# Feed-forwards over pairs of token tiles in seven block products, and the recurrent block in a phase of its own

**Trace summary.** One profiled execution on the slowest core, in us unless ns is written; L12 is line 12 of the kernel. 1 busy time (PEld: TensorE's weight loads), 2 busy tenths in 40 slices (PEclk: granted clock), 3 DMA queues, 4 the chain that ended last, 5 costly groups with the idle time before them and its releaser, 6 DMA issues.

```text
span 4925.8 us, 64171 instructions; the slowest of 8 cores (4917.3 to 4925.8 us)
## 1 busy us (share of the span) xinstructions
PE 4723.7 (96%) x21600; PEld 2123.6 (43%) x21600; DVE 2466.2 (50%) x4578; ACT 1736.3 (35%) x2768; POOL 14.4 (0%) x30
## 2 busy tenths in 40 slices
PE   6999969999999999999999999999999999999979
PEld 2444424444444444444444444444444444444434
DVE  4345446463555545446454454635456454464542
ACT  2242323433343333423434234333433334234332
POOL 0000000000000000000000000000000000000000
PEclk9999979999999999999999999999999999999989
DMA  9763342322323242142321323222242421422232
GB/s 220 173 153 121 103 154 103 120 103 92 114 86 138 85 143 84 64 154 95 128 103 52 137 103 120 103 98 108 85 147 79 150 85 54 154 103 103 103 137 86
DMA packets 78366, 559.95 MB, mean 114 GB/s; under 512 B 9440, under 2 KB 9440, under 8 KB 10464
## 3 DMA queue, kind: packets, MB, share of 16 engines
q1 hardware_dynamic: 74304, 528.57, 29.6%
q0 software_dynamic: 3744, 27.26, 3.6%
HBM read 522.24 MB, written 60.82 MB: 118 GB/s over the span
## 4 chain that ended last, share of the span: by engine, by line
PE 88%; issue 4%; DVE 3%; ACT 3%; DMA 1%; DVEq 0%; SPq 0%; ACTq 0%; POOLq 0%
PE ps L298 88%; ACT sf_t L383 2%; DVE si_t L560 1%; DVE hh_t L571 1%; DVE gg_t L576 1%; ACT hb_t L439 1%; PE ps L283 0%; DMA wslot<-wo_s 0%; DMA wslot<-w 0%; ACT L383 0%; DVE x_t L650 0%; DVE sf_t L524 0%; ACT q_t L397 0%; DVEq L63 0%; ACT q_t L394 0%
## 5 line engine op out<-in xcount | busy, mean ns | idle before, releaser
L298 PE MATMUL ps<-xn_t,wslot 128*128 128x512 bf16 x10240 | 2241.3, 380 | 27.8 <-DVE xn_t L550 16.5
L298 PE MATMUL ps<-hb_t,wslot 128*128 128x512 bf16 x8192 | 1836.5, 384 | 73.4 <-ACT hb_t L439 73.4
L298 PEld LDWEIGHTS ps<-xn_t,wslot 128*128 128x128 bf16 x10240 | 1002.9, 98 | 1246.1 <-issue 45.7
L439 ACT ACTIVATE hb_t<-ps,b_t 128x512 bf16<-128x512 f32 x1024 | 699.4, 685 | 1832.0 <-PE ps L298 1831.6
L650 DVE SCALAR_TENSOR_TENSOR x_t<-ps,x_t 128x512 f32<-128x512 f32 x1024 | 690.3, 686 | 1241.5 <-PE ps L298 1241.3
L298 PEld LDWEIGHTS ps<-hb_t,wslot 128*128 128x128 bf16 x8192 | 808.8, 99 | 1073.2 <-issue 132.8
L298 PE MATMUL ps<-xc_t,wslot 128*128 128x512 bf16 x2048 | 444.6, 379 | 0.0
L532 DVE TENSOR_TENSOR sf_t<-sf_t 128x512 f32<-128x512 f32 (+1 forms) x336 | 232.4, 692 | 171.1 <-ACT sf_t L360 141.3
L599 DVE SCALAR_TENSOR_TENSOR xc_t<-xa_t,wcf_t,xc_t 128x512 bf16<-128x512 bf16 x384 | 288.4, 751 | 41.0 <-DVE xc_t L599 0.5
L298 PEld LDWEIGHTS ps<-xc_t,wslot 128*128 128x128 bf16 x2048 | 200.5, 98 | 241.5
L298 PE MATMUL ps<-gg_t,wslot 128*128 128x512 bf16 x1024 | 231.0, 387 | 43.6 <-DMA wslot<-wo_s 40.3
(11 more groups left out here) (49 smaller groups left out, 1228.4 us busy)
## 6 DMA issues: line engine op xcount, KB each, us to landing
wslot<-w_s SPq DMA_DIRECT2D x264, 1024.0 KB, 8.4
wslot<-win_s SPq DMA_DIRECT2D x60, 1024.0 KB, 7.2
wslot<-wg_s SPq DMA_DIRECT2D x60, 1024.0 KB, 7.2
xout<-x_t SPq DMA_DIRECT2D x32, 1024.0 KB, 4.0
x_t<-x SPq DMA_DIRECT2D x30, 1024.0 KB, 9.1
wslot<-wo_s SPq DMA_DIRECT2D x30, 1024.0 KB, 13.0
wslot<-w POOLq DMA_DIRECT2D x16, 1024.0 KB, 25.2
w_s<-wslot SPq DMA_DIRECT2D x16, 1024.0 KB, 25.7
```

Of the source, the lines that this page charges most:

```text
L298: ins = e.matmul(ps[b][:], slots[it % NSLOT][:, o:o + P], rhs[:, k, :], start=(k == 0), stop=(k == KC - 1), skip_group_check=True)
L439: ins = e.activation(hb_t[hb_of[s]][:, c, :], ps[bank[i, 0, c]][:], AF.Relu, bias=b1_t[:, bi:bi + 1])
```

**Old kernel.**

| what | before |
|---|---|
| time, median of 3 | 4927.57 us (4927.35 to 4927.69) |
| the profiled execution | 4927.34 us, span of its slowest core 4925.8 us |
| PE (TensorE) busy | 4723.7 us, 96%, 21,600 matmuls |
| DVE (VectorE) busy | 2466.2 us, 50% |
| ACT (ScalarE) busy | 1736.3 us, 35% |
| POOL (GpSimd) busy | 14.4 us |
| DMA | 559.95 MB, mean 114 GB/s |
| the chain that ended last | PE 88%, issue 4%, DVE 3%, ACT 3%, DMA 1% |
| one DVE sum of 128x512 in fp32 | 685 to 692 ns |

**Reference program.**

```python
def hawk(x):                                  # width 1024, sequences of 2048 tokens
    gate, xa = split(x @ w_in.T)              # 1024 -> 2 * 1024
    xc = causal_conv(xa, w_conv, 4 taps) + b_conv          # per channel
    forget, inp = split(xc @ w_gates.T + b_gates)
    alpha = exp(-8 * softplus(forget_base) * sigmoid(forget))
    u = sqrt(1 - alpha**2 + 1e-6) * sigmoid(inp) * xc
    h = scan(h = alpha * h + u)               # along the tokens
    return (gelu(gate) * h) @ w_out.T

def ffn(x):                                   # 1024 -> 4096 -> 1024
    return relu(x @ w1 + b1) @ w2 + b2

x = x + 0.5 * ffn(layernorm(x))
x = x + hawk(layernorm(x))
x = x + 0.5 * ffn(layernorm(x))
```

**Modification.** The feed-forward is done for a pair of tiles at a time. Each product of a pair is cut into 2x2 blocks and made in seven block products in place of eight (the Winograd form of Strassen's scheme): the operands of the second to seventh product are blocks or sums of blocks of x and of the weights, and the products are added in PSUM, on VectorE and on ScalarE. The weight sums are made once, in the first pair, on GpSimd, cast by ScalarE and VectorE, and stored; later pairs stream 32 slots of 28 blocks each from there. The kernel has three phases: all first feed-forwards, hawk for all tiles, all second feed-forwards; x goes to memory and back between them. In hawk the convolution is four matmuls with diagonal matrices for a chunk, and the elementwise part of tile t-1 runs beside the projections of tile t.

In `pe_order`, x and g are the two halves of the input projection, v the convolution, F and I the gates, o the output projection. The diff, cut to its core:

```diff
+P1, P2, P3, P4, P5, P6, P7 = 1, 2, 3, 4, 5, 6, 7
+RAW_POS = {P2: 0, P1: 1, P7: 2, P6: 3, P4: 4, P5: 5, P3: 6}
...
+def groups(first, kind, hf):
+    base, n = (8 * hf, 8) if kind == "u" else (0, 4)
+    step = 1 if first else 2
+    return [tuple(range(base + i, base + i + step)) for i in range(0, n, step)]
+def sequence(gs):
+    out = []
+    for gi, g in enumerate(gs):
+        if gi == 0:
+            out += [(gi, m, P2) for m in g]
+        for prod in (P1, P7, P6, P4, P5):
+            out += [(gi, m, prod) for m in g]
+        if gi + 1 < len(gs):
+            out += [(gi + 1, m, P2) for m in gs[gi + 1]]
+        out += [(gi, m, P3) for m in g]
+    return out
+STAGES = (("u", 0), ("d", 0), ("u", 1), ("d", 1))
...
+def pe_order():
+    yield ("stat", 0)
+    yield ("stat", 1)
+    for f in (0, 1):
+        if f == 1:
+            for t in range(NT + 1):
+                if t < NT:
+                    yield ("x", t, 0)
+                    yield ("x", t, 1)
+                    for c in range(2, KC):
+                        yield ("x", t, c)
+                        yield ("v", t, c - 2)
+                    for c in range(KC):
+                        yield ("g", t, c)
+                        if c < 2:
+                            yield ("v", t, KC - 2 + c)
+                    for c in range(KC):
+                        yield ("F", t, c)
+                        yield ("I", t, c)
+                    if t == 0:
+                        yield ("stat", 18)
+                if t:
+                    for c in range(KC):
+                        yield ("o", t - 1, c)
+                        if c == 2 and t < NT:
+                            yield ("stat", 18 + t)
+        for p in range(NPAIR):
+            first = (f, p) == (0, 0)
+            for kind, hf in STAGES:
+                gs = groups(first, kind, hf)
+                n = 0
+                for gi, m, prod in sequence(gs):
+                    yield ("ffn", f, p, kind, hf, m, prod)
+                    n += 1
+                    if norms_beside(f, p) and not first:
+                        if (kind, hf, n) == ("d", 0, 18):
+                            yield ("stat", norms_beside(f, p)[0])
+                        if (kind, hf, n) == ("u", 1, 18):
+                            yield ("stat", norms_beside(f, p)[1])
+            if first:
+                yield ("stat", 2)
+                yield ("stat", 3)
...
+    bank, before = {}, {}
+    held = {}
+    nx = {}
+    order = list(pe_order())
+    ring = 0
+    cnt = 0
+    for u in order:
+        if u[0] == "stat":
+            continue
+        if u[0] == "ffn":
+            m, prod = u[1:6], u[6]
+            if m not in nx:
+                nx[m] = cnt
+                cnt += 1
+            b = nx[m] % 4 if prod in (P1, P6, P5, P3) else 4 + nx[m] % 2
+        else:
+            b = ring % 6
+            ring += 1
+        bank[u] = b
+        before[u] = held.get(b)
+        held[b] = u
...
+    def operand(u, k):
+        f, p, kind, hf, m, prod = u
+        n = 32 * f + 2 * p
+        if kind == "u":
+            b = xb[p % 2]
+            if prod == P1:
+                return b[:, k, 0:TS], ("xn", n, k // 2)
+            if prod == P2:
+                return b[:, k + 4, 0:TS], ("xn", n, 2 + k // 2)
+            if prod == P3:
+                return b[:, k + 4, TS:PT], ("xn", n + 1, 2 + k // 2)
+            i = {P5: 0, P6: 1, P7: 2, P4: 3}[prod]
+            return tx[:, i, k, :], ("tx", f, p, i, k // 2)
+        j = 8 * hf + k
+        i = {P1: 0, P3: 1, P2: 2, P7: 3, P5: 4, P6: 5, P4: 6}[prod]
+        ev = ("relu", f, p, j) if i < 3 else ("hx", f, p, j, i)
+        return hh8[:, k, i, :], ev
...
+        def product(key):
+            u = key[1:]
+            f, p, kind, hf, m, prod = u
+            nk = 4 if kind == "u" else 8
+            if before[key] is not None:
+                w.wait_ge("taken", *before[key])
+            for k in range(nk):
+                rhs, ev = operand(u, k)
+                w.wait_ge(*ev)
+                r, col = place(u, k)
+                w.wait_ge("w", r, prod) if (f, p) == (0, 0) else w.wait_ge("w", r)
+                ins = e.matmul(ps[bank[key]][:], wsl[r % NW][:, col:col + P], rhs,
+                               start=(k == 0 and prod in (P1, P2, P7)), stop=(k == nk - 1),
+                               skip_group_check=True)
+            ins.then_inc(S.sig("unit", *key), 1)
...
+            for kk in range(4):
+                o = (c * 4 + kk) * P
+                ins = e.matmul(ps[bank[key]][:], wd_t[:, o:o + P], xa_t[n % NXA][:, 1 + kk:1 + kk + TS],
+                               start=(kk == 0), stop=(kk == 3), skip_group_check=True)
...
+        def evict(f, p, kind, hf, m, prod):
+            key = ("ffn", f, p, kind, hf, m, prod)
+            n = nx[key[1:6]] % 2
+            w.wait_ge("unit", *key)
+            src = ps[bank[key]][:]
+            if prod == P3:
+                w.wait_ge("cin", "all")
+                ins = e.activation(hh8[:, m % 8, 3, :], src, AF.Relu, bias=b1_t[:, 2 * m:2 * m + 1])
+            else:
+                dst = {P2: t2_t, P7: p7_t, P6: u2_t}[prod]
+                prior = by_count.get(nx[key[1:6]] - 2)
+                if prior is not None and prior[2] == "u":
+                    w.wait_ge("sum3", *prior, {P2: P1, P7: P5, P6: P4}[prod])
+                ins = e.activation(dst[:, n, :], src, AF.Copy)
+            ins.then_inc(S.sig("act", "ev", *key), 1)
+            S.also("taken", *key)
+            S.also("copied", *key)
+        def up(f, p, hf, beside):
+            first = (f, p) == (0, 0)
+            gs = groups(first, "u", hf)
+            for gi, m, prod in sequence(gs):
+                if prod in (P2, P7, P6, P3):
+                    evict(f, p, "u", hf, m, prod)
+                if prod == P3 and m == gs[gi][-1]:
+                    beside(gi)
...
+        def root_of(t, c):
+            k = c % 2
+            w.wait_ge("alpha", t, c)
+            if c >= 2:
+                w.wait_ge("u", t, c - 2)
+            elif t:
+                w.wait_ge("u", t - 1, KC - 2 + c)
+            e.activation(q_t[:, k, :], sf_t[:, c, :], AF.Square).then_inc(S.sig("act", "as", t, c), 1)
+            w.wait_ge("act", "as", t, c)
+            w.wait_ge("cst", "one6")
+            e.activation(q_t[:, k, :], q_t[:, k, :], AF.Sqrt, scale=-1.0,
+                         bias=one6_t[:, 0:1]).then_inc(S.sig("act", "beta", t, c), 1)
+            S.also("beta", t, c)
+            if c:
+                carry(t, c - 1)
+        def carry(t, c):
+            w.wait_ge("h", t, c)
+            e.activation(hc_t[:, c:c + 1], hs_t[:, c % 2, TS - 1:TS], AF.Copy).then_inc(
+                S.sig("act", "hc", t, c), 1)
+            S.also("hc", t, c)
...
+        def hawk(t):
+            if t < NT:
                 for c in range(KC):
+                    key = ("x", t, c)
+                    n = t * KC + c
+                    w.wait_ge("unit", *key)
+                    if n >= NXA:
+                        pt, pc = divmod(n - NXA, KC)
+                        w.wait_ge("unit", "v", pt, pc)
+                        w.wait_ge("tail", pt, pc)
+                    e.activation(xa_t[n % NXA][:, 4:4 + TS], ps[bank[key]][:], AF.Copy).then_inc(
+                        S.sig("act", "xa", t, c), 1)
+                    S.also("taken", *key)
+                    S.also("xa", t, c)
+                    if t:
+                        exp_of(t - 1, c)
+                    if c >= 2:
+                        xc_evict(t, c - 2)
+                xc_evict(t, KC - 2)
+                xc_evict(t, KC - 1)
+            else:
                 for c in range(KC):
+                    exp_of(t - 1, c)
+            if t:
+                for c in range(KC):
+                    root_of(t - 1, c)
+                carry(t - 1, KC - 1)
+            if t == NT:
+                return
+            for c in range(KC):
+                key = ("g", t, c)
+                w.wait_ge("unit", *key)
+                if t >= 2:
+                    w.wait_ge("unit", "o", t - 2, KC - 1)
+                e.activation(gg_t[t % 2][:, c, :], ps[bank[key]][:], AF.Gelu).then_inc(
+                    S.sig("act", "gg", t, c), 1)
+                S.also("taken", *key)
+                S.also("gg", t, c)
+            for c in range(KC):
+                for kind, dst in (("F", sf_t), ("I", si_t)):
+                    key = (kind, t, c)
+                    w.wait_ge("unit", *key)
+                    if t:
+                        w.wait_ge("h", t - 1, c)
+                    o = (0 if kind == "F" else KC) + c
+                    e.activation(dst[:, c, :], ps[bank[key]][:], AF.Sigmoid,
+                                 bias=bg_t[:, o:o + 1]).then_inc(S.sig("act", kind, t, c), 1)
+                    S.also("taken", *key)
+                cast_square(18 + t, c)
+            stat_a(18 + t)
+            stat_b(18 + t)
...
+        def operand_sums(f, p):
```

(228 more changed lines are left out.)

1216 lines of the change are left out of this document (617 added, 599 removed).

**Effect.** The kernel now needs 4.4% more time.

The changed kernel takes 5,140.07 and 5,144.55 us, against 4,927.48 us before: the ratio is 1.0436, 95% interval 1.0411 to 1.0461.

What follows compares the result with a forecast made beforehand. TensorE was taken to bound the kernel: 4,335 us of matmuls plus idle terms 353, 24, 55, 45, 45, 20 and 60 gave 4,937, rounded to 4,940 us. The range was 4,780 to 5,070 us.

Steps and rivals of the forecast that it cites:

- until the first product: Start of the kernel: about 55 us of TensorE idle time, with two norms and operand sums ahead.
- two norms alone: Behind the first pair: two norms run alone, 45 us of further TensorE idle time.
- last recurrence: Hawk: the last recurrence adds 20 us of TensorE idle time.
- Fewer matmuls, 331 us less: Whole kernel: 21,600 matmuls become 20,064 at 0.216 us each, 4,335 us in place of 4,664.
- Stops of 23.5 us in 15 tiles, 353 us: Hawk: first Gelu waits behind square roots paced by VectorE at 2.66 us a chunk; TensorE stops, 353 us in all.
- 24 us for the clock behind the stops: Hawk: matmuls after a stop run slower, as 64 took 15.42 us in place of 13.81; 24 us more.
- The first pair 45 us above its matmuls: First pair of tiles: its weight sums wait for loads and GpSimd, 45 us of TensorE idle time.
- Nothing for the second pair: Second pair of tiles: the sum holds no idle term of its own for it.
- remaining waits, loads and the end 60: Whole kernel: last term of the sum, 60 us for waits and loads not listed elsewhere and the end.
- A first pair held by GpSimd and late weights: Opposite risk: GpSimd holds the first pair, or weights arrive late at some 200 GB/s a core; 5,050 us, no separate chance.

**Why the prediction was wrong.**

The prediction said 4,940 us, within 4,780 to 5,070; the time is 5,140 us. Two steps failed: the first pair of tiles was put at 45 us over its matmuls and took 155, and the second pair was given nothing of its own and took 96 us over. The main cause of the slowdown was forecast with its size. That the direction came out right says little: the forecast lay 12 us above the kernel before, with a chance of 0.48 for slower. The main cause of the measured outcome is the order of ScalarE's work in hawk: the Gelu evictions queue behind the eight square roots of the tile before, and TensorE stops for 24 us in each of 15 tiles, 358.5 us in all. With the roots moved ahead of that point, and the exponentials ahead of them, all work the same, the kernel took 4,789.9 us, 350 us less and 2.8% below the kernel before. So the change with these stops loses 4.4%, and without them it gains.

The forecast by stages, its terms put where they belong, against the trace:

| stage | forecast us | measured us |
|---|---|---|
| until the first product | 55 | 47 |
| first pair (193 of matmuls, with 45 more) | 238 | 348 |
| two norms alone | 45 | 34 |
| second pair | 194 | 290 |
| pairs 3 to 8 | 1,161 | 1,169 |
| hawk (1,217 of matmuls, stops 353, clock 24, last recurrence 20) | 1,614 | 1,680 |
| second feed-forward, 8 pairs | 1,548 | 1,558 |
| statistics, remaining waits, end | 81 | 12 |
| sum | 4,936 | 5,138 |

(The measured column runs from border to border, so the statistics and the small waits lie in its other rows, and 12 is only the end.)

- **Fewer matmuls, 331 us less.** Right (the two sums given, 4,664 and 4,335 us, differ by 329, a matter of rounding): 20,064 run, and in fourteen pair passes they take 195 us a pass at full clock, against 193 for the 896 matmuls alone, so seven products in place of eight pay in full there. VectorE's added sums did not bound these passes: it was busy 804 of 1,169 us in pairs 3 to 8.
- **Stops of 23.5 us in 15 tiles, 353 us.** Right: 358.5 us, up to 24.3 us each. The chain of three VectorE operations was put at 2.66 us a chunk and runs at 2.78 us. The Trainium skill ("ScalarE: Activation LUTs", section What ACT_TABLE_LOAD costs) gives a switch of tables about 2.66 us with its drain; this trace differs: the load starts at 2750.49 us and the first Gelu at 2751.78 us, 1.29 us later. The forecast used the 1.28 us of the trace before and was right to.
- **24 us for the clock behind the stops.** Right: after a stop of 24 us 32 matmuls take 8.97 us, after a stop of 2 us, with the roots moved, 7.07 us. That is 1.9 us a stop, 28 us in 15 tiles.
- **The first pair 45 us above its matmuls.** This step failed: it is 155 us. The forecast let the weight sums wait for loads and GpSimd, and had no row for a GpSimd sum of 128x512 in fp32 (1.26 to 1.35 us, four to a unit of weights) nor for VectorE beside it. The wait was another: of 174 us that GpSimd stood before the first sum of a unit, 121 were for VectorE to cast the unit before and 26 for loads. VectorE casts behind its evictions, and ScalarE's evictions stand behind a cast that waits for GpSimd, so each chunk goes once round three queues, 10.25 us in the trace where its 28 matmuls need 6.0. With the sums on 8 of 512 columns the first pair took 288 us in place of 348 and the kernel 61 us less, and the small bf16 sums of VectorE fell from 1112 to 420 ns. With two chunks to a group in the up products, which takes away 14 us of waits for evictions, nothing changed (5,142.3 us). That this round of casts, sums and evictions paces the pair is read from the trace and fits both runs; no run took it apart, and how the other 95 us of the 155 divide stays open.
- **Nothing for the second pair.** This step failed as well: "remaining waits, loads and the end 60" had to hold it. A first pair held by GpSimd and late weights were named, but as alternatives to each other and to the forecast, at 5,050 us in all; both came, and the two pairs took 206 us more than the sum had for them. The second pair took 96 us too long. Five casts of 2 MB each from memory to memory are issued just as its slots are loaded; a slot took 75.5 us to land in place of 5.0, and TensorE waited 74 us for three of them. With the casts spread over five later pairs the second pair took 208 us, and the kernel 47 us less, as 27.5 us of waits for slots came back in those pairs, with a granted clock of 0.95 to 0.98 around most of them.
- **Hawk's borders.** Hawk as a whole took 66 us more than forecast: 25.3 us are one wait at its start that the forecast did not name, for GpSimd to clear the head of the first convolution operand. GpSimd did it late, since it stood in order behind loads of x that wait for the last stores. The last recurrence cost 34 us in place of 20: the final output projection took 48 us for 14 us of matmuls. Some 10 us are in the stops and their clock, 7 are matmuls of the statistics, which the forecast counts in its last row, and the rest is not divided.

Set against each other: beyond its 4,335 us of matmuls the changed kernel has 804 us, and the kernel before 262 us beyond its 4,664. Of the 804 us, 359 are the stops in hawk and 28 the clock behind them, 251 lie in the first and second pair, and 166 in the start, the two norms, hawk's borders and the rest. So 542 us more of these stand against 329 us of matmuls saved, and 213 us are lost.

**What to carry to other kernels.**

When a block is moved into a phase of its own, go through the in-order queue of each engine for one period and ask which eviction stands behind a chain that another engine paces; TensorE then stops for that chain less what its free banks hold, and the same work moved by one loop can give most of it back (here 350 us of 5,140, where the stops and their clock had cost 387). Price the one-time part of a cheaper algorithm, here the operands that it must make from the weights, from rows of the very engine that will do it, with its neighbours busy, and lay all bulk transfers of the first milliseconds on one time line. Savings that each remove a separate wait add up, and a run with both shows that they are separate: with the roots moved and the casts spread, 350 and 47 us alone, the kernel took 4,738.9 us, 401 us less.

**What the runs showed of the hardware that was not expected.**

- VectorE's bf16 sum of two tiles of 128x512 took 420 ns with GpSimd almost idle and 1112 ns in the mean (1306 ns median, 1486 at most) beside GpSimd's fp32 sums of 1.26 to 1.35 us each; between the two runs only the size of GpSimd's sums was changed. The Trainium skill ("GPSIMD Engine Reference", section Specifications) says that GpSimd's interfaces to SBUF are shared with VectorE and that they contend when VectorE has two SBUF inputs or a two-port mode; the trace agrees. VectorE's casts of 128x512 from fp32 to bf16 went from 420 ns to 592 and 734 ns in the mean beside the sums, while its sums with one operand in PSUM stayed at 685 ns.
- Casting transfers from memory to memory filled the DMA engines at half the counted rate: between 480 and 560 us their busy share was 0.94 to 1.02 at 127 to 132 GB/s (a cast from fp32 to bf16 is listed with the 2 MB that it writes; whether the count holds the 4 MB that it reads, the trace does not show), where plain loads of weights and x reached 250 GB/s and more at 0.75 to 0.8:

```profile
480.00:500.00 20.00, 5.41 (x13) 1.90 (x14) 0.75 (x1) 0.60 (x1) 0.00 (x0) 0.50 1.02 127
...
580.00:600.00 20.00, 20.00 (x94) 9.10 (x93) 15.80 (x25) 6.63 (x12) 3.22 (x6) 1.00 0.75 254
```
- Around long stops TensorE's granted clock was 0.50 (480 to 500 us above), the lower of its two levels, 1.2 GHz; a stop of 24 us cost the next matmuls 1.9 us, and a stop of 2 us cost them nothing.
